# Rows sorted by expert through memory, plain fp32 scores and values, and unrolled supersteps in an early-fusion layer

### What is the reference?

```python
def _L0_attn_ref(hidden_states, Wq, Wk, Wv, Wo):      # WIN = 64, 16 heads of 16
    ...
    scores = jnp.einsum('bnqhd,bnkhd->bnhqk', q, k) / jnp.sqrt(jnp.asarray(dh, q.dtype))
    attn = jax.nn.softmax(scores, axis=-1)
    ctx = jnp.einsum('bnhqk,bnkhd->bnqhd', attn, v)
    ...
def _L0_ffn_ref(x, gate_w, expert_w):
    logits = xf @ gate_w.T
    w, sel = jax.lax.top_k(logits, TOP_K)
    w = jax.nn.softmax(w.astype(jnp.float32), axis=1).astype(xf.dtype)
    w_full = jnp.zeros((n, NUM_EXPERTS), dtype=xf.dtype)
    w_full = w_full.at[jnp.arange(n)[:, None], sel].add(w)
    expert_out = jnp.einsum('nc,edc->ned', xf, expert_w)
    out = jnp.einsum('ne,ned->nd', w_full, expert_out)
    ...
h = _L0_tok_ref(x, ...)
h = jnp.concatenate([h, txt], axis=1)
h = h + _L0_attn_ref(_layernorm(h, axis=-1), Wq, Wk, Wv, Wo)
h = h + _L0_ffn_ref(_layernorm(h, axis=-1), gate_w, expert_w)
```

### What was edited?

Each normalised row is written twice into memory, to places sorted by its two experts, by indirect transfers that GpSimd issues; counts and ranks come from matmuls with 0/1 matrices and steps on VectorE. There are three phases: the 13 rest tiles, window tiles 0 to 7, window tiles 8 to 11. The sorted rows are read back in slots of 128 rows of one expert, transposed, split and multiplied with that expert alone (its number is read into a register), the results stored to memory, gathered by token with indirect transfers, and added with two weights. Slots come in pairs, five pairs in each of the supersteps 2 to 7 and the rest behind them. Window tiles 12 to 15 are still multiplied with all experts. Scores and values are one plain fp32 product in place of three and five; the softmax subtracts the maximum on VectorE and takes one exponential per sample on ScalarE, its sum comes from a column of ones beside the values; the normalisations move from ScalarE to VectorE. All supersteps are written out. The diff is cut; `rest_...` and `ranks` are the routing steps left out.

```diff
+PH_FIRST = (0, NR, NR + 8)
+PH_TILES = (NR, 8, 4)
+PH_TOKENS = (NREST, 8 * P, 4 * P)
...
+PH_SLOTS = tuple((2 * n + NE * (P - 1)) // P for n in PH_TOKENS)
...
+PAIRS_IN = ((), (), range(0, 5), range(5, 10), range(10, 15), range(15, 20), range(20, 25), range(25, 30),
+            range(30, NPAIR))
...
+GET_EARLY = (0, 0, 0, 0, 0, 3, 3, 0)
+GET_LATE = (0, 0, 0, 0, 0, 3, 4, 0)
+ADD_EARLY = (0, 0, 0, 0, 0, 0, 3, 4)
+ADD_LATE = (0, 0, 0, 0, 0, 3, 3, 0)
...
+                for n in range(count):
+                    sp.dma_start(xs[:, q % NXS, n],
+                                 xs_dram[ph][bass.ds(start_at[ph, i + n], P)]).then_inc(m[f"d_xs{q % NXS}"], 16)
...
+            def put_rest(n, r0, r1):
+                wait(pool, "index_ready", n + 1)
+                for r in range(r0, r1):
+                    rows = slice(0, RLAST if r == RT else P)
+                    for k in range(2):
+                        pool.indirect_dma_start(
+                            out=xs_dram[0][:], out_offset=bass.IndirectOffsetOnAxis(index[rows, r, k:k + 1], 0),
...
+            def get_back(n):
+                kind, t = BACK_ORDER[n]
...
+                for k in range(2):
+                    pool.indirect_dma_start(
+                        out=back[rows, n % NGB, k], out_offset=None, in_=ys_dram[ph][:],
+                        in_offset=bass.IndirectOffsetOnAxis(index_y[rows, u, k:k + 1], 0)
+                    ).then_inc(m[f"d_back{n % NGB}"], 16)
...
+            for s in range(1, NG):
+                if s + 1 < NG:
+                    deviation_1(s + 1)
+                got = get_some(GET_EARLY[s])
+                if s == 1:
+                    put_rest(0, 7, 10)
+                deviation_w(2 * s)
+                if s == 1:
+                    put_rest(0, 10, NR)
+                if s <= 6:
+                    put_window(s - 1)
+                deviation_w(2 * s + 1)
+                got = get_some(GET_LATE[s])
+            got = get_some(len(BACK_ORDER) - got)
...
             def softmax_exp(t, b):
-                wait(act, "max_done", 2 * t + b + 1)
-                for c in range(8):
-                    i = act.activation(prob[:, c, b], SP_[:, b, WIN * c:WIN * (c + 1)], ACT.Exp,
-                                       bias=neg_max[:, b, c:c + 1], accum_out=ssum[:, c, b:b + 1])
-                if b == 1:
-                    i.then_inc(m["exp_done"], 1)
-            def prob_hi(t):
+                wait(act, "sub_done", 2 * t + b + 1)
+                act.activation(prob[:, :, b], prob[:, :, b], ACT.Exp).then_inc(m["exp_done"], 1)
+            def take_prob(t):
                 wait(act, "pT_done", t + 1)
-                copy(pT_hi[:].rearrange("p c q -> p (c q)"),
-                     SP_[:].rearrange("p b n -> p (b n)")).then_inc(m["pT_hi_done"], 1)
+                wait(act, "pv_done", t)
+                copy(pT[:].rearrange("p c q -> p (c q)"),
+                     SP_[:].rearrange("p b n -> p (b n)")).then_inc(m["pT_taken"], 1)
...
+                n = SLOT_PAIRS[q][2]
+                copy(ys[:, q % NYS, 0:n], XY[:, 0:n]).then_inc(m["y_taken"], 1)
+                ph, i, _ = SLOT_PAIRS[q]
+                wait(act, "y_taken", q + 1)
+                act.dma_start(ys_dram[ph][P * i:P * (i + n)].rearrange("(n p) d -> p n d", p=P),
+                              ys[:, q % NYS, 0:n]).then_inc(m[f"d_ys{q % NYS}"], 16)
...
+                dve.tensor_tensor(prob[:, :, b], SP_[:, b].rearrange("p (c k) -> p c k", k=WIN),
+                                  neg_max[:, b].unsqueeze(2).to_broadcast([P, 8, WIN]),
+                                  ALU.add).then_inc(m["sub_done"], 1)
...
+                wait(dve, f"d_back{n % NGB}", 32 * (n // NGB + 1))
+                dve.scalar_tensor_tensor(out=acc[rows], in0=back[rows, n % NGB, 0], scalar=wgt[rows, u, 0:1],
+                                         in1=acc[rows], op0=ALU.mult, op1=ALU.add).then_inc(m["back_part"], 1)
+                wait(dve, "back_part", n + 1)
+                dve.scalar_tensor_tensor(out=acc[rows], in0=back[rows, n % NGB, 1], scalar=wgt[rows, u, 1:2],
+                                         in1=acc[rows], op0=ALU.mult, op1=ALU.add).then_inc(m["back_added"], 1)
...
-                        q = [part[:, c, 2 * j + b].rearrange("p h q -> p (h q)") for part in (q_hi, q_lo)]
-                        k = [part[:, c, 2 * j + b].rearrange("p h k -> p (h k)") for part in (k_hi, k_lo)]
-                        i = split_product(SP_[:, b, D * c:D * (c + 1)], [(q, k)])
+                        i = pe.matmul(SP_[:, b, D * c:D * (c + 1)],
+                                      q_bd[:, g % 2, c, 2 * j + b].rearrange("p h q -> p (h q)"),
+                                      k_bd[:, g % 2, c, 2 * j + b].rearrange("p h k -> p (h k)"),
+                                      start=True, stop=True)
...
-                    terms = [(pT_hi, 0), (pT_hi, 1), (pT_hi, 2), (pT_lo, 0), (pT_lo, 1)]
-                    for n, (pr, v) in enumerate(terms):
-                        i = pe.matmul(O_[:, c].rearrange("p b h d -> p (b h d)"), pr[:, c],
-                                      v_bd[v][:, 8 * j + c].rearrange("p b d -> p (b d)"),
-                                      start=(n == 0), stop=(n == len(terms) - 1))
+                    i = pe.matmul(value_at(c), pT[:, c], v_bd[:, 8 * j + c].rearrange("p b d -> p (b d)"),
+                                  start=True, stop=True)
...
+                for a in range(count):
+                    for k in range(KD):
+                        i = pe.transpose(XT[:, a, k], xs[:, q % NXS, a, P * k:P * (k + 1)], ident)
...
+                    w = bass.ds(expert_at[ph, i0 + a] * D, D)
+                    i = split_product(XY[:, a], [((xs_hi[:, q % 2, a, k], xs_lo[:, q % 2, a, k]),
+                                                  (e_hi[:, k, w], e_lo[:, k, w])) for k in range(KD)])
...
+                t0, t1, g = 2 * s, 2 * s + 1, s + 1
+                plan = slot_plan(s)
+                def slot(place):
+                    if place in plan:
+                        q, half, turn = plan[place]
+                        if turn is not None:
+                            slot_t(turn)
+                        slot_expert(q, half)
+                scores(t0)
...
+                if s > 1:
+                    slot_t(PAIRS_IN[s][0])
+                if g < NG:
+                    wait(pe, "v_taken", 2 * (s + 1))
+                    embed(g)
...
+                slot(0)
+                transpose_prob(t0)
+                if g < NG:
+                    wait(pe, "res_done", 2 * s)
+                    embed_back(g, 0)
...
+                slot(1)
+                if g < NG:
+                    embed_back(g, 1)
+                if s > 0:
+                    transpose_norm2(t0 - 1)
+                slot(2)
+                values(t0)
+                if g < NG:
+                    wait(pe, "win_added", 2 * g + 2)
+                if s == 0:
+                    rest_logits(6)
+                else:
+                    logits(t0 - 1)
+                scores(t1)
+                slot(3)
+                if g < NG:
+                    transpose_norm1(g, 0)
+                slot(4)
+                if g < NG:
+                    wait(pe, "x1_lo_done", 2 * g + 1)
+                    transpose_norm1(g, 1)
+                slot(5)
+                if s > 0:
+                    wait(pe, "lg_taken", s)
+                transpose_context(t0)
+                if g < NG:
+                    wait(pe, "x1_lo_done", 2 * g + 2)
+                    project(g, 0, "q_done")
+                transpose_prob(t1)
+                project_out(t0)
...
+                slot(6)
+                if g < NG:
+                    wait(pe, "q_taken", 2 * (g + 1))
+                    project(g, 1, "k_done")
+                wait(pe, "res_done", t0 + 1)
+                if 0 < s < NG - 1:
+                    u0 = NR + t0 - 2
+                    ph = 1 if u0 < PH_FIRST[2] else 2
+                    ranks(s, PH_FIRST[ph], u0, u0 + 2, U_[:, PX_W:PX_W + 2 * NE])
+                values(t1)
...
+                for ph in (1, 2):
+                    if NR + t0 == PH_FIRST[ph] + PH_TILES[ph]:
+                        count_members(ph, U_[:, TOT:TOT + NE])
+                slot(7)
+                if g == NG:
+                    dense_chunk(0, 0)
+                transpose_norm2(t0)
+                if g < NG:
+                    wait(pe, "k_taken", 4 * (g + 1))
+                    project_v(g)
+                if 0 < s < NG - 1:
+                    wait(pe, "base_ready", s + 1)
+                    if s in (4, 6):
+                        wait(pe, "totals_taken", (0, 4, 6).index(s) + 1)
+                logits(t0)
+                slot(8)
+                if g == NG:
+                    dense_chunk(0, 1)
+                transpose_context(t1)
+                slot(9)
+                if g == NG:
+                    dense_chunk(0, 2)
```

(183 more changed lines are left out.)

1395 lines of the change are left out of this document (738 added, 657 removed).

### What did one profiled run look like?

The page is one execution under the profiler, slowest core; times in us unless marked ns, Lnnn a source line. Parts: engine busy times, 40 slices in busy tenths (PEclk is TensorE's granted clock), DMA queues, the critical chain, the costliest instruction groups (busy, mean ns, idle before and its releaser), DMA issues.

```text
span 345.9 us, 7908 instructions
## 1 busy us (share of the span) xinstructions
PE 326.5 (94%) x2502; PEld 285.0 (82%) x2502; DVE 260.4 (75%) x665; ACT 226.1 (65%) x783; POOL 181.7 (53%) x372
## 2 busy tenths in 40 slices
PE   1669899999999999999999999999999999999995
PEld 1448878988998889888889898988898898887874
DVE  4476888877878686869686968686868778788775
ACT  1556768865697669765986499739974897672100
POOL 5477760797147914692368317750866066634140
PEclk9959999999999999999999999999999999999999
DMA  7960200001000100020001000200000000000000
GB/s 239 404 219 2 63 22 1 17 15 54 16 17 14 52 15 12 3 66 15 0 15 66 15 0 15 64 17 0 15 15 0 15 15 17 15 19 16 17 15 23
DMA packets 9168, 14.05 MB, mean 41 GB/s; under 512 B 1108, under 2 KB 6484, under 8 KB 8970
## 3 DMA queue, kind: packets, MB, share of 16 engines
q1 hardware_dynamic: 8432, 12.95, 11.1%
q10 hardware_dynamic: 720, 0.91, 0.8%
HBM read 10.11 MB, written 3.74 MB: 40 GB/s over the span
## 4 chain that ended last, share of the span: by engine, by line
PE 88%; ACT 3%; DVE 3%; POOL 2%; DMA 2%; issue 1%; SPq 0%; DVEq 0%; POOLq 0%
PE expert_bank L930 45%; PE proj_bank L930 10%; PE proj_bank L964 7%; PE score_bank L930 6%; PE value_bank L1030 5%; PE score_bank L1019 4%; PE small_bank L930 3%; PE small_bank L947 3%; PE norm_t_bank L936 2%; DMA wlin<-wlinT 2%; ACT prob L470 1%; PE small_bank L1038 1%; PE norm_t_bank L979 1%; PE small_bank L972 1%; DVE v_rest L749 1%; ACT v_bd L437 1%
## 5 line engine op out<-in xcount | busy, mean ns | idle before, releaser
L930 PE MATMUL expert_bank<-e_hi,x_hi 128*128 128x512 f32 x232 | 99.6, 429 | 1.5 <-DVE e_lo L793 1.5
L930 PE MATMUL expert_bank<-e_hi,x_lo 128*128 128x512 f32 x232 | 92.2, 398 | 0.0
L930 PE MATMUL expert_bank<-e_lo,x_hi 128*128 128x512 f32 x232 | 92.0, 397 | 0.0
L470 ACT ACTIVATE prob<-score_bank,neg_max 128x64 f32<-128x64 f32 x256 | 76.4, 352 | 4.7 <-DVE neg_max L707 4.6
L670 DVE SCALAR_TENSOR_TENSOR win<-expert_bank,wfull,win 128x256 f32 (+1 forms) x128 | 61.5, 480 | 9.8 <-PE expert_bank L930 3.5
L470 ACT ACTIVATION_READ_ACCUMULATOR prob<-score_bank,neg_max 128x1 f32 x256 | 63.0, 246 | 0.0
L670 DVE SCALAR_TENSOR_TENSOR rst<-expert_bank,wfull,rst 128x256 f32<-128x256 f32 (+1 forms) x104 | 49.6, 477 | 16.3 <-PE expert_bank L930 13.0
L309 POOL TENSOR_TENSOR ve<-mv,eps_col 128x1 f32<-128x1 f32 x32 | 7.2, 223 | 94.9 <-DVE mv L640 94.9
L930 PEld LDWEIGHTS expert_bank<-e_hi,x_lo 128*128 128x128 f32 x232 | 44.0, 189 | 10.7
L930 PEld LDWEIGHTS expert_bank<-e_hi,x_hi 128*128 128x128 f32 x232 | 44.1, 190 | 9.9 <-DVE e_lo L793 1.9
L930 PEld LDWEIGHTS expert_bank<-e_lo,x_hi 128*128 128x128 f32 x232 | 44.3, 191 | 5.9
(11 more groups left out here) (102 smaller groups left out, 794.9 us busy)
## 6 DMA issues: line engine op xcount, KB each, us to landing
xg<-xT SPq DMA_DIRECT2D x8, 432.0 KB, 3.2
e_raw<-expT SPq DMA_DIRECT2D x4, 512.0 KB, 7.9
out_win<-win SPq DMA_DIRECT2D x16, 128.0 KB, 1.7
out_rest<-rst SPq DMA_DIRECT2D x12, 128.0 KB, 1.7
rst<-rest SPq DMA_DIRECT2D x1, 1280.0 KB, 11.4
wlin<-wlinT SPq DMA_DIRECT2D x2, 384.0 KB, 6.9
win<-txt_win SPq DMA_DIRECT2D x2, 378.0 KB
w_raw<-wqkvo ACTq DMA_DIRECT2D x1, 512.0 KB, 7.7
```

The lines of the kernel that those rows point to most:

```text
L470: i = act.activation(prob[:, c, b], SP_[:, b, WIN * c:WIN * (c + 1)], ACT.Exp, bias=neg_max[:, b, c:c + 1], accum_out=ssum[:, c, b:b + 1])
L930: i = pe.matmul(out, lhs, rhs, start=(n == 1), stop=(n == 3 * len(terms)))
```

### How fast was the old version?

| what | value |
|---|---|
| time, median of 2 (range) | 347.37 us (346.98 to 347.75) |
| profiled execution: span | 345.9 us |
| TensorE busy / weight loads | 326.5 us (94%) / 285.0 us (82%) |
| VectorE, ScalarE, GpSimd busy | 260.4 (75%), 226.1 (65%), 181.7 us (53%) |
| chain that ended last, by engine | PE 88%, ACT 3%, DVE 3%, POOL 2%, DMA 2% |
| its largest links | expert_bank 45%, proj_bank 10% and 7%, score_bank 6% and 4%, value_bank 5% |
| HBM | 10.11 MB read, 3.74 MB written |

### Faster or slower?

The kernel now needs 12.2% more time.

The changed kernel takes 389.95 us (median of 2, 388.11 to 391.79) against 347.37: the ratio is 1.122, with a 95% interval of 1.109 to 1.135. The forecast was 292.

The account below looks back on a forecast made before the run. The prediction took TensorE to bound the kernel before. It summed 147 us for supersteps 2 to 6, 48 for supersteps 0 and 1, and 97 for start, last superstep and tail to 292 us, between 270 and 322.

Parts of the forecast that it names:

- prices of chunks, slots and scores: TensorE's work: a chunk about 1.40 us, a slot with transposes 0.92, four scores 1.74 against 1.52 before.
- TensorE bounds the kernel before: In a middle stretch before the change, TensorE is busy for all 38.00 us, VectorE for 28.13 and ScalarE for 28.70.
- Supersteps 0 and 1 at 24 us each: First two supersteps: no slots fill the waits of softmax, so 24 us each rather than 19, 48 together.
- Supersteps 2 to 6 at 29.4 us: Each keeps 19.2 us of other work plus ten slots, 9.2 us, and about 1 us of waits; 147 together.
- Start, last superstep and tail at 97 us: About 94 us before, 45 of it chunks; now 42 us of slots and chunks, some 6 of lone gathers and stores.
- VectorE and GpSimd under the new period: Whole kernel: VectorE swaps expert adds for other steps, GpSimd issues about 100 indirect transfers; both expected under the new period.
- The way in which it could end slower: Supersteps: two attention chains run one behind the other, 18 us each, about 355 us in all; slower by over 2%: 0.08.

### Why was the prediction wrong?

In what follows a superstep does the attention of one group of four samples and what is interleaved with it; there are eight, 0 to 7. The end is superstep 7 and all that follows it, and the start is what precedes the first softmax of superstep 0. A chunk multiplies 128 rows with two experts, a slot 128 sorted rows with one.

**The main cause.** The change takes work from TensorE, but less than was forecast, and most of that work filled waits. TensorE's busy time fell from 326.5 to 298.4 us, while its idle time rose from 19.4 to 87.9 us; the difference is the 40 us by which the kernel is slower. 33.5 us of it came in the end, which took 88.65 us instead of 55.15: 9.0 more of TensorE's work and 24.5 more of its waiting. In supersteps 0 to 6, where the gain was expected, it was lost to dearer work, waits and a slower clock. No single new part accounts for all of it: with every indirect transfer and fill left out the kernel took 370.1 us, still above the 347.4 before, and with the factors of scores and values in bf16, which took 41.6 us off TensorE's busy time, it took 371.3, only 18.6 us less.

**The step that failed.** The prediction prices the changed kernel by TensorE's work, with small additions for waits. By its prices of chunks, slots and scores TensorE would have been busy for some 254 us (326.5 less 162.4 for the old chunks, plus 86.8 for slots and the chunks that stay, plus 3.5 for scores) and idle for 38. It was busy for 298 and idle for 88. So of the 98 us that are missing, about 44 are time of TensorE's work above its price, the slower clock included, and about 50 are waits. That TensorE bounds the kernel before was right: it was busy for all of 179.65 us in supersteps 2 to 6.

**Supersteps 0 and 1 at 24 us each, for waits with no slots to fill them: 72.1 us instead of 48.** This term was off by half: 33.6 us of chunks left and the time stayed at that of before, 71.8. It was 70 to 76 us in every run. The two have different holds. In superstep 1 of the changed kernel the chain of waits runs through GpSimd, where a small step of a normalisation stands behind eight indirect transfers, 10 us; with the transfers left out it runs through TensorE at a granted clock of 0.69 and the superstep takes 36.4 us instead of 34.7; with the transfers out and useless products added, which bring the clock to 0.96, it takes 32.6, 3.7 of them those products. Superstep 0 took 35.4 to 39.4 us whatever was changed. About half of its chain, without transfers, is on VectorE and ScalarE, mostly in softmax, context and the routing of the rest tiles; no run shortened these steps, so that this is read from the chain and not shown.

**Supersteps 2 to 6 at 29.4 us: 33.2 to 34 us, and two of over 40.** The two long ones are the starts of phases, where the sorted rows must all be written, filled up and read before the first slot; with the writing and the fills left out they took 33.6 and 33.5 us, so that this costs 14 us. The prediction has no term for it. In the others TensorE still sets the length, and the terms were too small. Superstep 3 was priced at 28.4 us of work and 1 of waits and took 31.1 and 2.1 (the three lie at 1.9 to 3.1 us of waits). The values of its two window tiles cost 1.8 us each instead of 1.17, which the sum takes as unchanged; ten slots with their transposes cost 9.8 us instead of 9.2; and the scores, 1.83 us a tile instead of 1.52, cost 0.6 more, an increase that the prediction works out nearly right (1.74) and then leaves out of its sum. With bf16 factors supersteps 3 and 4 fell to 30.

**Start, last superstep and tail at 97 us: 132.6.** Most of this is the end. The forecast counted 21 slots and 16 chunks there (20 slots by the trace), and allowed 6 us in which gathers and stores stand alone; TensorE is idle for 28 us. 10.5 us of it are waits for the splits of slots, which stand in VectorE's order behind adds of chunks just multiplied; 4.2 are waits for such adds themselves, 3.2 of them one stop behind a gather; some 9 lie behind its last product, where VectorE adds the last gathered rows and the last rows are stored (3.5 before). Without the transfers the end took 84.8 us; with three banks for all dense chunks and useless work in the first supersteps besides, 81.9; and with VectorE's splits put before its adds as well, 73.7. The remaining 18.5 us above the end of before, 6.0 of TensorE's work and 12.6 of its waiting, were not settled. The start was 4.6 us longer than before; it varied by more than that, from 39.7 to 46.2 us, between runs that hardly touch it, and the cause is open.

**VectorE and GpSimd under the new period: right by their totals, and of no use.** VectorE was busy 61% and GpSimd 34% of the span. They hold TensorE by where a step stands in their order, which a sum of busy time doesn't show: VectorE's order alone was worth 8.2 us in the end, and GpSimd sets superstep 1 with 24 us of work in 35.

**The way in which it could end slower came nearer, with a mechanism that holds only in part.** It had the attention's chains, behind VectorE's longer queue and GpSimd's transfers, keep every superstep at 36 us, with a longer tail, for 355 us. GpSimd's queue does this in superstep 1 and VectorE's steps seem to in superstep 0, but supersteps 3, 4 and 6 stayed TensorE's, at 33 to 34 us, the starts of phases were not in it, and the tail was longer than even that sentence had it.

That all supersteps are written out was not tried alone.

### What carries over to other kernels?

When the bounding engine's work is cut, ask at each place what that work was covering: write out the chain of steps between engines without it, and take the longer of the two as the new period. Work that moves behind the last superstep is priced by the order in which the other engines serve it, not by its sum. And an indirect trip through memory that must be complete before it is read is a stop at each of its phases, 7 us each here, unless other work is kept back for it, which was not tried.

### What did the runs show of the hardware?

An indirect transfer of 128 rows of 1 KB occupied GpSimd for 1.27 us in a row of them (0.97 busy and 0.30 between), whether it scattered or gathered, and its rows landed 2.3 to 5.4 us after the issue.
